# Spread filler rows, three groups gathered ahead of the score stage, and two masks made on GpSimd

## What was changed

Three edits.

1. The filler edge records at the end of the edge list, whose source was -1 (brought to 0 by a maximum with 0), now carry sources spread over the nodes.
2. The ring of fetched rows, its indices and semaphores live from the tile stage on. The tile stage makes the sources of tile columns 0 to 3 before those of 4 to 7, casts the indices of groups 0, 1 and 2, and GpSimd gathers these three groups in that stage; the score stage's GpSimd starts at group 3. The scratch of the tile stage lies in the second half of the ring; `bound` and `count` lie in `scores`.
3. In the softmax stage GpSimd makes the masks `in_first` and `in_last`, and VectorE waits for them where it first uses them.

```diff
+EARLY = 3
 # stage_tiles, gpsimd
-                                             ).then_inc(S["gathered"], 16)
+                                             ).then_inc(S["first_meta" if j < GROUP else "gathered"], 16)
+            for g in range(EARLY):
+                pool.wait_ge(S["index_set"], 1 if g == 0 else EARLY)
+                for b in range(GROUP):
+                    nc.gpsimd.indirect_dma_start(out=M["kv"][:, g * GROUP + b, :], out_offset=None, in_=R["kv"],
+                                                 in_offset=bass.IndirectOffsetOnAxis(ap=M["index"][:, g, b:b + 1], axis=0)
+                                                 ).then_inc(M["gathered"][g], 16)
 # stage_tiles, vector
+            dve.wait_ge(S["first_meta"], 16 * GROUP)
+            nc.vector.tensor_scalar(src_f[:, 0:GROUP], field(0)[:, 0:GROUP], 0.0, None, ALU.max).then_inc(S["src_set"], 1)
...
-            nc.vector.tensor_scalar(src_f[:], field(0), 0.0, None, ALU.max).then_inc(S["src_set"], 1)
+            nc.vector.tensor_scalar(src_f[:, GROUP:], field(0)[:, GROUP:], 0.0, None, ALU.max).then_inc(S["src_set"], 1)
 # stage_tiles, scalar
+            def sources(b):
+                act.wait_ge(S["turned"], b + 1)
+                to = M["src"][:, 0:TS_ROWS, :].rearrange("p r c -> p c r")
+                nc.scalar.copy(to[:, 4 * b:4 * b + 4, :], turn_ps[b][:, :, 0:TS_ROWS]).then_inc(S["src_back"], 1)
+                act.wait_ge(S["src_back"], b + 1)
+                for g in range(b, EARLY, 2):
+                    nc.scalar.activation(M["index"][:, g, :], M["src"][:, g // 2, 4 * b:4 * b + 4], ACT.Copy
+                                         ).then_inc(S["index_set"], 1)
+            sources(0)
+            act.wait_ge(S["gathered"], 16 * (TS_COLS - GROUP))
             nc.scalar.copy(dst_f[:], field(1)).then_inc(S["dst_set"], 1)
+            sources(1)
             nc.scalar.copy(by_tile(type_b), field(2)).then_inc(S["type_set"], 1)
 # stage_scores, gpsimd
-            with pool.Fori(0, RTURNS) as i:
-                for g in range(RING):
-                    pool.wait_ge(S["index_ready"], i * RING + g + 1)
-                    pool.wait_ge(v_out[g], i * 16)
+            def turn(i, groups):
+                for g in groups:
+                    pool.wait_ge(S["index_ready"], i * RING + g + 1 - EARLY)
+                    if not isinstance(i, int):
+                        pool.wait_ge(v_out[g], i * 16)
...
+            turn(0, range(EARLY, RING))
+            with pool.Fori(1, RTURNS) as i:
+                turn(i, range(RING))
 # stage_softmax, gpsimd
+            for k, (mask, end) in enumerate(((in_first, seg[:, 0:1]), (in_last, seg[:, W - 1:W]))):
+                nc.gpsimd.tensor_scalar(mask[:], seg[:], end, None, ALU.is_equal).then_inc(S["same_end"], 1)
+                pool.wait_ge(S["same_end"], k + 1)
+                nc.gpsimd.tensor_scalar(mask[:], mask[:], -1.0, BIG, ALU.add, ALU.mult).then_inc(S["masked"], 1)
 # stage_softmax, vector
-            st.mark(nc.vector.tensor_scalar(in_first[:], seg[:], seg[:, 0:1], None, ALU.is_equal))
-            then(nc.vector.tensor_scalar(in_last[:], seg[:], seg[:, W - 1:W], None, ALU.is_equal))
-            st.mark(nc.vector.tensor_scalar(in_first[:], in_first[:], -1.0, BIG, ALU.add, ALU.mult))
-            then(nc.vector.tensor_scalar(in_last[:], in_last[:], -1.0, BIG, ALU.add, ALU.mult))
...
             for h in range(H):
+                dve.wait_ge(S["masked"], 2)
                 then(nc.vector.scalar_tensor_tensor(out=most[:, h, :], in0=in_first[:], scalar=carry_t[:, 0, h:h + 1],
 # host
+    arrays["edges"][E:, 0] = np.arange(P) * (N // P)
```

More of the change, by code:

```diff
@@ L374, in stage_tiles @@
         start_i = sb("t_start_i", [TS_ROWS, TS_COLS], I32)
-        meta = sb("t_meta", [TS_ROWS, TS_COLS, 3 * P], I32)
         blk_node = sb("t_blk_node", [TS_ROWS, TS_COLS])
[L377 to L381, removed]
+        scratch = M["kv"][0:TS_ROWS, RING * GROUP // 2:, :].rearrange("p a c -> p (a c)")
+        meta = scratch[:, 0:3 * TS_COLS * P].bitcast(I32).rearrange("p (t x) -> p t x", t=TS_COLS)
+        src_f, dst_f, local, valid, low = (scratch[:, (3 + k) * TS_COLS * P:(4 + k) * TS_COLS * P]
+                                           .rearrange("p (t e) -> p t e", e=P) for k in range(5))
         local_b = sb("t_local_b", [TS_ROWS, TS_COLS * P], BF16)
@@ L396, in stage_tiles @@
         turn_ps = [ctx.enter_context(nc.psum_tensor(f"t_turn_ps{b}", [P, 4, P], F32)) for b in range(4)]
-        names = "counted totals number_set placed stored steps turned back table_in src_set dst_set type_set local_set local_stored seg_set cleared items_set"
+        names = "counted totals number_set placed stored steps turned back table_in src_set dst_set type_set local_set local_stored seg_set cleared items_set index_set src_back"
         S = {n: sem("t_" + n) for n in names.split()}
         S["gathered"] = M["edges_in"]
+        S["first_meta"] = M["first_edges_in"]
         field = lambda k: meta[:].rearrange("p t (e c) -> p t e c", c=3)[:, :, :, k]
@@ L508, in _ @@
             st.settle()
-            dve.wait_ge(S["gathered"], 16 * TS_COLS)
+            dve.wait_ge(S["gathered"], 16 * (TS_COLS - GROUP))
             wide = lambda x: x[:, :, None].broadcast_to([TS_ROWS, TS_COLS, P])
-            nc.vector.tensor_scalar(src_f[:], field(0), 0.0, None, ALU.max).then_inc(S["src_set"], 1)
+            nc.vector.tensor_scalar(src_f[:, GROUP:], field(0)[:, GROUP:], 0.0, None, ALU.max).then_inc(S["src_set"], 1)
             dve.wait_ge(S["dst_set"], 1)
@@ L527, in _ @@
             dve.wait_ge(S["cleared"], 1)
-            dve.wait_ge(S["back"], 4)
+            dve.wait_ge(S["back"], 2)
+            dve.wait_ge(S["src_back"], 2)
         @block.scalar
         def _(act):
[L532 to L536, removed]
+            def sources(b):
                 act.wait_ge(S["turned"], b + 1)
                 to = M["src"][:, 0:TS_ROWS, :].rearrange("p r c -> p c r")
-                c = 4 * b
-                nc.scalar.copy(to[:, c:c + 4, :], turn_ps[b][:, :, 0:TS_ROWS]).then_inc(S["back"], 1)
+                nc.scalar.copy(to[:, 4 * b:4 * b + 4, :], turn_ps[b][:, :, 0:TS_ROWS]).then_inc(S["src_back"], 1)
[5 more added lines that the diff above has]
+            act.wait_ge(S["gathered"], 16 * (TS_COLS - GROUP))
+            nc.scalar.copy(dst_f[:], field(1)).then_inc(S["dst_set"], 1)
+            sources(1)
+            nc.scalar.copy(by_tile(type_b), field(2)).then_inc(S["type_set"], 1)
             act.wait_ge(S["local_set"], 1)
@@ L547, in _ @@
             for b in range(4):
-                pe.wait_ge(S["src_set" if b < 2 else "seg_set"], 1)
+                pe.wait_ge(S["src_set" if b < 2 else "seg_set"], b + 1 if b < 2 else 1)
                 x = src_f[:] if b < 2 else by_tile(M["segment"])
@@ L573, in stage_scores @@
         sem = lambda name: ctx.enter_context(nc.semaphore(name))
-        kv = sb("s_kv", [P, RING * GROUP, 2 * C])
-        index = sb("s_index", [P, RING, GROUP], I32)
+        kv, index, gathered = M["kv"], M["index"], M["gathered"]
         local = sb("s_local", [P, 2, HALF * P], BF16)
@@ L595, in stage_scores @@
         mv_ps = ctx.enter_context(nc.psum_tensor("s_mv_ps", [P, MI], F32))
-        gathered = [sem(f"s_gathered{g}") for g in range(RING)]
         rows_in = [sem(f"s_rows_in{h}") for h in range(2)]
@@ L701, in turn @@
                     scores(2 * b + 1, i)
-            for g in range(RING):
+            for g in range(EARLY, RING):
                 indices(g, 0)
@@ L924, in stage_softmax @@
         mixed_out = [sem(f"x_mixed_out{w}") for w in range(2)]
-        names = "mixed_done mixed_copied items_in mix_in zeroed sums_zeroed node_set paired vw_done vw_copied z_done z_read steps turned copied ends_turned ends_ready carry_turned exp_ready back_turned back"
+        names = "same_end masked mixed_done mixed_copied items_in mix_in zeroed sums_zeroed node_set paired vw_done vw_copied z_done z_read steps turned copied ends_turned ends_ready carry_turned exp_ready back_turned back"
         S = {n: sem("m_" + n) for n in names.split()}
@@ L2188, in build @@
         M["edges_in"] = ctx.enter_context(nc.semaphore("edges_in"))
+        M["first_edges_in"] = ctx.enter_context(nc.semaphore("first_edges_in"))
+        M["gathered"] = [ctx.enter_context(nc.semaphore(f"s_gathered{g}")) for g in range(RING)]
         M["mix_in"] = ctx.enter_context(nc.semaphore("mix_in"))
-        M["softmax_steps"] = 41
+        M["softmax_steps"] = 37
         M["nodes"] = {n: ctx.enter_context(nc.semaphore("n_" + n)) for n in ("fixed_in", "wo_in")}
@@ L2203, in build @@
                 M["wmix"] = queries.enter_context(nc.sbuf_tensor("wmix", [P, KC, 2 * MI], F32))
-                placing = ExitStack()
-                for name, height in (("bound", P), ("count", EROWS)):
-                    M[name] = placing.enter_context(nc.sbuf_tensor(name, [height, NBLK], F32))
```

(5 more changed lines are left out.)

## The program it belongs to

```python
xn = _layernorm(x)
# graph attention, H = 4 heads of D = 64, on xn (+ 0.1 * query_emb)
Q, K, V = (heads(enh @ W + b) for W, b in ((Wq, bq), (Wk, bk), (Wv, bv)))
mod_k = K[src] + 0.2 * rel_w[edge_type][:, None, :]
scores = jnp.einsum('ehd,ehd->eh', Q[dst], mod_k) / D ** 0.5
ex = jnp.exp(scores - segment_max(scores, dst)[dst])
w = ex / segment_sum(ex, dst)[dst]
agg = segment_sum(w[:, :, None] * V[src], dst)
...
x = x + attention(xn) + mixer(xn)
x = x + experts(layernorm(x))
```

## Where the time went without the edit

| what | value |
|---|---|
| median time of three runs | 2431.66 us |
| profiled execution, its own span | 2688.0 us |
| tile stage, about | 166 to 195 us of the span |
| score stage, about | 195 to 1530 us of the span |
| one source gather, GpSimd busy (832 of them) | 0.953 us |
| wait ahead of the gathers in total | 528.7 us |
| indirect DMA queue | 262.55 MB, 31.1% of 16 engines' span |
| TensorE / VectorE / GpSimd busy over the span | 76% / 67% / 54% |

### One profiled run, no edit

One profiled execution on the slowest core, in us unless ns is written; L12 is line 12 of the kernel. 1 busy time (PEld: TensorE's weight loads), 2 busy tenths in 40 slices (PEclk: granted clock), 3 DMA queues, 4 the chain that ended last, 5 costly groups with the idle time before them and its releaser, 6 DMA issues. The chain is left out here.

```text
span 2688.0 us, 50400 instructions
## 1 busy us (share of the span) xinstructions
PE 2053.3 (76%) x11356; PEld 1424.0 (53%) x11357; DVE 1812.8 (67%) x3157; ACT 866.2 (32%) x2796; POOL 1455.5 (54%) x1358
## 2 busy tenths in 40 slices
PE   8945666666666666665666679999987999969997
PEld 4523443443443344343344457777775556558886
DVE  6864677777777777777777878788878787441121
ACT  4530111101101111111111267777763555542221
POOL 4646556666566566566566237777766444113432
PEclk9976777777777777777777889999999999989999
DMA  6648888888888888888889958888864463375441
GB/s 217 224 149 258 272 283 285 282 295 285 287 286 289 288 284 289 287 283 289 291 281 288 248 206 291 280 280 276 281 216 136 143 224 132 120 275 181 167 159 61
DMA packets 388110, 649.78 MB, mean 242 GB/s; under 512 B 40234, under 2 KB 235950, under 8 KB 387924
## 3 DMA queue, kind: packets, MB, share of 16 engines
q1 hardware_dynamic: 200132, 277.43, 31.4%
q0 software_dynamic: 77824, 262.55, 31.1%
q10 hardware_dynamic: 110096, 109.07, 11.6%
HBM read 471.00 MB, written 178.83 MB: 242 GB/s over the span
## 5 line engine op out<-in xcount | busy, mean ns | idle before, releaser
L721 POOL DMA_INDIRECT s_kv<-kv_d,s_index x832 | 792.6, 953 | 528.7 <-issue 230.3
L867 PE MATMUL s_q_ps<-q,s_is_dst 128*128 x2496 | 426.5, 319 | 240.8 <-issue 217.0
L867 PEld LDWEIGHTS s_q_ps<-q,s_is_dst 128*128 128x128 bf16 x2496 | 262.0, 110 | 350.8 <-issue 279.0
L1362 PE MATMUL a_sum_ps<-a_w,a_is_dst 128*128 128x260 f32 x1760 | 403.1, 387 | 20.6 <-DVE sums L1333 11.9
L771 DVE TENSOR_TENSOR s_key<-s_kv,s_rel_ps 128x1024 f32<-128x1024 f32 x208 | 252.6, 1214 | 241.3 <-remote 233.4
L1275 POOL TENSOR_TENSOR a_w<-a_v,a_w 128x512 f32<-128x512 f32 x220 | 299.3, 1366 | 165.9 <-ACT a_w L1232 107.1
L1362 PEld LDWEIGHTS a_sum_ps<-a_w,a_is_dst 128*128 128x128 f32 x1760 | 328.0, 191 | 95.7 <-issue 25.1
L776 DVE TENSOR_TENSOR s_key<-s_key,s_q_ps 128x1024 f32<-128x1024 f32 x208 | 253.9, 1221 | 95.5 <-remote 76.2
L671 ACT COPY scores<-s_part 128x32 f32 (+1 forms) x104 | 22.6, 218 | 864.0 <-DVE s_part L781 716.2
L1248 ACT ACTIVATE a_w<-a_v,a_w 128x64 f32<-128x64 f32 x1100 | 285.7, 335 | 3.6 <-DMA a_v<-v_d 3.6
L1309 DVE SCALAR_TENSOR_TENSOR a_is_dst<-node_of,first_node,a_col_ps 128x256 f32<-128x256 f32 x440 | 208.6, 475 | 82.7 <-PE a_sum_ps L1362 64.9
(11 more groups left out here) (308 smaller groups left out, 2879.8 us busy)
## 6 DMA issues: line engine op xcount, KB each, us to landing
a_v<-v_d SPq DMA_DIRECT2D x440, 256.0 KB, 3.7
v_d<-s_kv ACTq DMA_DIRECT2D x208, 512.0 KB
s_local<-local_d SPq DMA_DIRECT2D x106, 256.0 KB
xh_d<-h_hid SPq DMA_DIRECT2D x24, 1024.0 KB, 7.5
s_kind<-type_d SPq DMA_DIRECT2D x212, 64.0 KB
s_kv<-kv_d,s_index POOLq DMA_INDIRECT x832
kv_d<-pkv SPq DMA_DIRECT2D x50, 256.0 KB, 2.0
wd<-in_L_ffn_Wd SPq DMA_DIRECT2D x8, 1024.0 KB, 11.9
```

Of the source, the lines that this page charges most:

```text
L721: nc.gpsimd.indirect_dma_start(out=kv[:, g * GROUP + b, :], out_offset=None, in_=R["kv"], in_offset=bass.IndirectOffsetOnAxis(ap=index[:, ...
L867: ins = nc.tensor.matmul(q_ps[b][:, u, :], is_dst[:, h, e], M["q3"][:, bass.ds(regs[g % GROUPS * GROUP + u], 1), j, :] .rearrange("p a c - ...
L1362: ins = nc.tensor.matmul(sum_ps[(g * PAIRS + k) % BANKS][:], is_dst[:, g % WRING, 2 * k + u, :], w[:, g % WRING, 2 * k + u, :], start=(u = ...
```

## Measured

The edit saved 0.75% of the run time.

The changed kernel takes 2412.38 us (median of 4 runs, 2411.41 to 2413.32) against 2430.61 us before (4 runs, 2428.73 to 2433.06): 18.2 us less, a ratio of 0.9925 with a 95% interval of 0.9911 to 0.9939.

What follows compares the result with a forecast made beforehand. Score stage bound by transfers and TensorE's waits for them, softmax start by VectorE; 9, 5 and 2.8 us sum to 17 us of the 2688 us profile, scaled to about 15 us: 2417 us, range 2407 to 2429.

Steps and rivals of the forecast that it cites:

- filler term: End of score stage: filler tiles all fetch row 0, lowering the transfer rate; at most 7 us can go, 5 us taken.
- first-groups term: Start of score stage: three groups gathered in the tile stage end the gather backlog 10 to 12 us sooner; 9 us taken.
- cost that was set against it: Tile stage ends near 199 us instead of 194.7, costing other engines some 4 us, mostly hidden behind the backlog.
- masks term: Start of softmax stage: masks moved to idle GpSimd come off VectorE's chain; 2.8 us.
- rival: Score stage start: TensorE's slow 20 us is fixed cost; stage starts 4 to 5 us later, near 2435 us; no own chance.

## Review

### Why the time was forecast nearly right, and for which wrong reasons

The forecast was 2417 us, 15 us less; measured were 2412.4 us and 18.2 us less. The total fits by luck, as none of the three terms does: two of them, 11.8 us together, came to nothing, and the third was taken at less than a third of what it turned out to be, 5 us for 17.5.

**The main cause** is the filler rows. The 26 filler tiles, the last six groups and half of one before them, all fetched row 0 of the K and V rows. With nothing changed but the spread of these rows the kernel took 2412.9 us instead of 2430.4 us, 17.5 of the 18.2 us. With one row a packet of the gathers' queue took 0.300 us, with spread rows 0.133 us; the last six groups took 7.9 us each instead of 4.9 us. Two different rows instead of one gave 15.3 us of it, 128 neighbouring ones 17.1 us, so it is all lanes reading one row that costs. Why the memory or the queue serves one row so slowly is not shown by any run.

**The filler term, sized at 5 us, was the right mechanism with the wrong size.** The prediction said that the filler gathers of one row lower the transfer rate at the end of the score stage, and capped the gain by VectorE's busy time there, 27.7 of 35 us. That cap came from an execution in which the whole stage was slow, 6.4 us a group (1335 us for 208), so the repeated row seemed to add little to it. In a second profile of the same kernel, whose span of 2433 us fits the timed runs, a group takes 5.0 us and VectorE is busy nine tenths of the time (883 of 950 us); there the six filler groups stand out with 2.9 us each, 17 us in all. The sign was in plain sight: a profiled span of 2688 us for a kernel timed at 2431 us. The difference was scaled away by a ratio, as if every stage were stretched alike. Between the two profiles it is 255 us, and the score stage alone accounts for it: 1335 us for VectorE in the first (194.7 to 1530.1 us) and 1077 us in the second (196.0 to 1273.0 us).

**The first-groups term, 9 us, failed.** It said that TensorE is held up at the start of the score stage while gathers queue, and that three groups gathered ahead, in the tile stage, end that sooner. In that second profile VectorE's first product follows its first key by 1.3 us; there is no such hold-up. The late product that the prediction read belongs to the long execution: there the twelve query matmuls of the second group took from 212.87 to 230.71 us with gaps that no releaser ends, in the second profile 1.49 us. What caused the gaps is not shown. With the three groups gathered ahead and nothing else changed the kernel took 2429.6 us against 2430.4 us. The cost that was set against it, a later end of the tile stage, was taken as 4 us and mostly hidden; it was 8.8 us (VectorE entered the score stage 36.96 instead of 28.18 us after the tile stage began). GpSimd's last early gather was issued 5.6 us after VectorE's last operation of the tile stage, and the score stage began 3.9 us after that, where the kernel before had 0.7 us behind VectorE's last operation. None of it was hidden, since VectorE's first key waits for TensorE, and TensorE for a load that is issued only in the stage: with the whole change, its first product there began at 216.19 us, released by that load, 10.3 us after VectorE had entered the stage. What came back is another thing than was forecast: VectorE waits less in the first 48 groups (their keys take 228.3 us instead of 240.9, and the pace is the same from there on), and first to last key is 12.6 us shorter, which fits a stock of three groups being used up but is not shown to be that. Of the 12.6 us, 10.3 pay for the late first key, and the rest is no more than single executions differ by.

**The masks term, 2.8 us, failed.** It said that four mask operations moved from VectorE to an idle GpSimd come off VectorE's chain. VectorE did lose the four operations, but GpSimd did not do them for nothing: with this edit alone the kernel took 2430.4 us, as before. While GpSimd reads and writes the masks, four of VectorE's scans take 2.83 to 2.87 us instead of 2.28 to 2.29 us, and the first, no longer held up by the masks, waits 0.57 us for ScalarE's scores. The Trainium skill, in "SBUF — State Buffer", section "Who interferes with whom", says that a VectorE instruction with two SBUF inputs contends with a GpSimd instruction that reads SBUF. These scans have two such inputs, and the traces agree that they are slowed. The Trainium skill, in the same section, calls the port pair that the two engines share an exclusive lock. A lock that GpSimd holds over the whole of its shown spans is not what these rows show: four scans lost 0.54 to 0.59 us each beside GpSimd operations shown as 1.15 to 4.91 us long, and the first, begun 0.04 us before GpSimd's first mask operation, lost nothing (2.29 us). With the whole change the stage is 0.45 us shorter up to the last `ends` copy (24.12 against 24.57 us).

The rival that the forecast named, a slow start of TensorE that is a fixed cost of the stage, so that the early groups only delay it by 4 to 5 us, was half of the truth. The first key does come nearly as long after VectorE enters the stage (14.7 us with the early groups alone, 13.2 us before), and 10.3 us later in all; but 12.6 us came back. Without the filler rows the change would have left the kernel where it was, as the two other edits, each made alone, did.

### What to carry to other kernels

Padding that points every lane at the same row was not free here (17.5 us for 26 tiles): spread it; two rows were nearly enough. When a profiled span is far from the timed runs, take another profile before anything is sized from it; a ratio did not correct for it here, because the stretch lay in one stage. Gathers moved ahead of a stage barrier delayed all engines by 8.8 us, and 2.8 us of work moved from VectorE to GpSimd was paid back by the VectorE operations that ran beside it or waited for another engine.

### What was not expected of the hardware

- Gathers of one 2 KB row by all lanes: 0.300 us a packet (3.3 KB on average) against 0.133 us with spread rows and 0.139 us with two rows in turn.
- A comparison against a per-partition scalar of 104 x 1024 elements took 0.73 to 0.77 us on VectorE and 4.5 to 4.9 us as GpSimd's shown span beside VectorE's scans, while the following two-constant operation of the same size took 1.15 to 1.17 us there.
- The stage barrier came 3.8 us after GpSimd's last gather was issued (202.04 to 205.87 us, whole change), against 0.7 us after VectorE's last copy in the kernel before (195.4 to 196.0 us in the second profile). Whether GpSimd waits there for its transfers was not tried.
